# Expert rows gathered into two buffers, token norms moved into the self attention, and one-hot marks made eight at a time on three engines

**Trace summary.** One profiled execution on the slowest core, in us unless ns is written; L12 is line 12 of the kernel. 1 busy time (PEld: TensorE's weight loads), 2 busy tenths in 40 slices (PEclk: granted clock), 3 DMA queues, 4 the chain that ended last, 5 costly groups with the idle time before them and its releaser, 6 DMA issues. The chain is left out here.

```text
span 3162.8 us, 48552 instructions
## 1 busy us (share of the span) xinstructions
PE 2549.5 (81%) x16519; PEld 1666.4 (53%) x16613; DVE 1879.2 (59%) x3332; ACT 1481.4 (47%) x2039; POOL 790.8 (25%) x952
## 2 busy tenths in 40 slices
PE   1899899889899676599999576999955788777887
PEld 0666566666666453233333232555535666666766
DVE  5655656656555485488888365777756444444443
ACT  2645546546447132177777211666631333333332
POOL 2323323223323111111111111122230333333333
PEclk9999999999999787789999787999975788888888
DMA  4000000000000384443332022322202333343331
GB/s 95 15 1 13 13 0 13 0 13 7 0 0 1 87 242 139 132 117 96 106 95 70 25 77 92 79 74 70 70 26 80 116 105 111 104 112 107 95 108 46
DMA packets 178473, 217.58 MB, mean 69 GB/s; under 512 B 45295, under 2 KB 123376, under 8 KB 178320
## 3 DMA queue, kind: packets, MB, share of 16 engines
q1 hardware_dynamic: 162560, 181.16, 19.0%
q0 software_dynamic: 15760, 34.40, 4.5%
HBM read 156.68 MB, written 64.55 MB: 70 GB/s over the span
## 5 line engine op out<-in xcount | busy, mean ns | idle before, releaser
L1088 DVE TENSOR_REDUCE l_maxes<-l_ps 128x2 fp32r<-128x1024 f32 x256 | 311.3, 1221 | 64.6 <-PE l_ps L966 61.3
L1141 ACT ACTIVATE l_probs<-l_ps 128x1024 f32<-128x1024 f32 x256 | 258.1, 1022 | 92.2 <-PE l_ps L1005 91.8
L328 POOL TENSOR_TENSOR l_added_probs<-l_probs 128x384 f32<-128x384 f32 x128 | 133.6, 1043 | 621.6 <-ACT l_probs L567 621.6
L460 DVE TENSOR_REDUCE l_maxes<-l_ps 128x1 fp32r<-128x128 f32 (+3 forms) x512 | 214.8, 481 | 80.1 <-PE l_ps L675 77.2
L1088 DVE TENSOR_REDUCE sa_maxes<-sa_ps 128x2 fp32r<-128x1024 f32 (+3 forms) x256 | 203.9, 820 | 90.2 <-PE sa_ps L974 90.1
L697 PE MATMUL l_ps<-l_Q,l_K 128*128 128x256 f32 (+2 forms) x512 | 204.7, 400 | 8.8 <-DVE l_V L468 6.3
L1141 ACT ACTIVATE sa_probs<-sa_ps 128x1024 f32<-128x1024 f32 (+1 forms) x192 | 166.5, 881 | 90.7 <-PE sa_ps L1014 90.7
L438 DVE SCALAR_TENSOR_TENSOR l_K<-l_ps,l_bk,l_K 64x512 fp32r<-64x512 f32 x128 | 95.1, 743 | 184.7 <-ACT l_K L541 184.7
L567 ACT ACTIVATE l_probs<-l_ps 128x1280 f32<-128x1280 f32 x128 | 157.7, 1232 | 72.6 <-PE l_ps L699 72.6
L2374 POOL DMA_INDIRECT out_dram<-ex_acc,rt_put x76 | 83.2, 1095 | 416.6 <-DVE ex_acc L2535 399.2
L2463 ACT ACTIVATE ex_w_hi<-ex_raw 128x768 fp32r<-128x768 f32 x114 | 94.8, 834 | 190.1 <-PE ex_ps L2439 175.1
(11 more groups left out here) (371 smaller groups left out, 6556.1 us busy)
## 6 DMA issues: line engine op xcount, KB each, us to landing
ex_raw<-in_L_ffn_w_dram SPq DMA_DIRECT2D x171, 256.0 KB, 3.2
l_QS<-l_q SPq DMA_DIRECT2D x192, 64.0 KB, 2.2
l_KS<-l_k SPq DMA_DIRECT2D x192, 64.0 KB, 2.2
sa_QS<-sa_q SPq DMA_DIRECT2D x192, 64.0 KB, 2.2
l_v<-kv_V SPq DMA_DIRECT2D x8, 1024.0 KB, 4.3
l_V<-l_v SPq DMA_DIRECT2D x32, 256.0 KB, 2.6
sa_KS<-sa_k SPq DMA_DIRECT2D x192, 32.0 KB, 1.8
X<-in_x_dram SPq DMA_DIRECT2D x8, 512.0 KB, 3.9
```

The lines of the kernel that those rows point to most:

```text
L328: pool.tensor_tensor(added, probs[:, s, P:S], probs[:, s, COLS_AT[1]:COLS_AT[1] + S - P], ALU.add).then_inc(add_steps, 1)
L460: ins = dve.tensor_reduce(maxes[:, h % 2, qt:qt + 1], ps[:, at:at + (qt + 1) * P], AX, ALU.max)
L1088: dve.tensor_reduce(self.maxes[:, n % 3, slot:slot + HALF + 1:HALF], ps[:, to:to + 2 * BANK].rearrange("p (e m) -> p e m", e=2)[:, :, off: ...
L1141: act.activation(self.probs[:, n % 4, :, to:to + w], ps[:, at:at + 2 * BANK].rearrange("p (e m) -> p e m", e=2)[:, :, 0:w], ACT.Exp, scale ...
```

**Old kernel.**

| | us |
|---|---|
| time, median of 3 runs | 3164.12 (3163.83 to 3167.68) |
| the profiled execution's own time | 3164.84 |
| its span | 3162.8 |
| TensorE busy (share of the span) | 2549.5 (81%) |
| VectorE busy | 1879.2 (59%) |
| ScalarE busy | 1481.4 (47%) |
| GpSimd busy | 790.8 (25%) |
| from 2468 us to the end (the 19 tiles): TensorE busy of 692 us | 546.2 |

**Computes.**

```python
x = x + _attention(_rmsnorm(x, g1), wq, wk, wv, wo)
x = x + _moe(_rmsnorm(x, g2), gate, w1, w2, w3)

def _moe(x, gate, w1, w2, w3):
    xf = x.reshape(-1, D)                                  # 4096 x 256
    probs = jax.nn.softmax(xf @ gate, axis=-1)             # 4 experts
    w, idx = jax.lax.top_k(probs, TOP_K)                   # 2 of 4
    w = w / jnp.sum(w, axis=-1, keepdims=True)
    comb = jnp.einsum('nk,nke->ne', w, jax.nn.one_hot(idx, 4))
    for e in range(4):
        h = jax.nn.silu(xf @ w1[e]) * (xf @ w3[e])         # 768 wide
        out = out + comb[:, e:e + 1] * (h @ w2[e])
    return out.reshape(B, S, D)
```

**Modification.** The row gathers alternate between two buffers, each with its own semaphore; the loop on GpSimd issues stores, then the sums of the next tile, then the rows of the one after. The norms of seven of the eight batches are computed inside the self attention phase: statistics on VectorE, roots and scaling on GpSimd; the last batch is done as before at the start of the expert phase. The marks of one round (8 of them) are made by two VectorE operations with broadcast operands, one ScalarE and one GpSimd operation. Some tiles move into the space of X, which is free by then. The places where TensorE turns a tile and where VectorE picks its shares and adds its sums are not changed.

```diff
@@ expert phase, GpSimd
             def take_rows(j):
-                if j >= 1:
-                    pool.wait_ge(x_turned, j)
-                    pool.wait_ge(picked_ready, j)
-                for t in range(TT):
-                    pool.indirect_dma_start(taken[:, t, :], None, rows, offset(route.take, j, t)).then_inc(row_ld, 16)
+                if j >= Routing.SLOT_TILES:
+                    return
+                if j >= 2:
+                    pool.wait_ge(x_turned, j - 1)
+                    pool.wait_ge(picked_ready, j - 1)
+                for t in range(RT):
+                    pool.indirect_dma_start(taken[:, j % 2, t, :], None, rows, offset(route.take, j, t)).then_inc(row_ld[j % 2], 16)
...
             take_rows(0)
+            take_rows(1)
+            take_sums(0)
             for j in range(Routing.SLOT_TILES):
-                if j + 1 < Routing.SLOT_TILES:
-                    take_rows(j + 1)
-                take_sums(j)
                 put_sums(j)
+                take_sums(j + 1)
+                take_rows(j + 2)
@@ expert phase, TensorE
             def turn(j):
-                pe.wait_ge(row_ld, 16 * TT * (j + 1))
+                pe.wait_ge(row_ld[j % 2], 16 * RT * (j // 2 + 1))
@@ self attention, VectorE, in add(i, t)
+                k = TT * i + t
+                if 0 <= k - 2 < NORMED:
+                    dve.wait_ge(stats_taken, k - 1)
+                    dve.bn_aggr(norm.mean_var[:, k - 2, :], norm.stats[:, k - 2, :]).then_inc(var_ready, 1)
+                if 0 <= k - 1 < NORMED:
+                    dve.wait_ge(heads.x_added, k)
+                    dve.bn_stats(norm.stats[:, k - 1, :], XP[:, (k - 1) * D:k * D]).then_inc(stats_taken, 1)
@@ self attention, GpSimd, in the loop over steps
+                if heads.projection_at(n - 1):
+                    i, t = heads.projection_at(n - 1)
+                    if i >= 1 and t == 1:
+                        norm.root(pool, i - 1, var_ready, TT * i, square_steps, 3 * (i - 1), rstd_ready)
+                    if i >= 1 and t == 2:
+                        pool.wait_ge(rstd_ready, i)
+                        pool.wait_ge(sums_made, TT * i)
+                        for k in range(TT * (i - 1), TT * i):
+                            norm.scale(pool, XP, k, scaled)
@@ expert phase, TensorE, logits
         for i in range(B):
-            pe.wait_ge(self.scaled, TT * (i + 1))
+            if i == B - 1:
+                pe.wait_ge(self.scaled, TT)
@@ marks: VectorE
-            for k in range(8):
-                g, j = 4 * r + k // 2, k % 2
-                dve.tensor_scalar(self.in_lane[:, r % 2, k, :], self.lanes[:, :], self.lo[:, g, j:j + 1], None, ALU.is_equal)
-                dve.tensor_scalar(self.in_column[:, r % 2, k, :self.COLS], self.columns[:, :], self.hi[:, g, j:j + 1],
-                                  self.lane_1[:, 0:1], ALU.is_equal, ALU.mult)
-                ins = dve.tensor_scalar(self.in_column[:, r % 2, k, self.COLS:], self.columns[:, :], self.hi[:, g, j:j + 1],
-                                        float(g), ALU.is_equal, ALU.mult)
+            dve.tensor_tensor(self.hit[:, r % 2, :, :], self.columns[:, :].unsqueeze(1).to_broadcast([P, 8, self.COLS]),
+                              hi.unsqueeze(2).to_broadcast([P, 8, self.COLS]), ALU.is_equal).then_inc(self.hit_ready, 1)
+            dve.tensor_tensor(self.in_lane[:, r % 2, :, :], self.lanes[:, :].unsqueeze(1).to_broadcast([P, 8, P]),
+                              lo.unsqueeze(2).to_broadcast([P, 8, P]), ALU.is_equal).then_inc(self.marked_dve, 1)
+    def pool_marks(self, pool):
+        for r in range(self.G // 4):
...
+            pool.tensor_tensor(self.in_column[:, r % 2, :, 1, :], self.hit[:, r % 2, :, :],
+                               group.unsqueeze(2).to_broadcast([P, 8, self.COLS]), ALU.mult).then_inc(self.marked_pool, 1)
+    def act_marks(self, act):
+        for r in range(self.G // 4):
...
+            act.activation(self.in_column[:, r % 2, :, 0, :], self.hit[:, r % 2, :, :], ACT.Copy,
+                           scale=self.lane_1[:, 0:1]).then_inc(self.marked_act, 1)
```

More of the change, by code:

```diff
@@ L1922, in _, with phase_self_attention @@
             pipeline(dve, B, body)
-def phase_self_attention(nc, X, XP, consts, out, w_o, parts):
+def phase_self_attention(nc, X, XP, norm, consts, out, w_o, parts):
     identb, identr, neg_ident, pick, cut = (consts[n] for n in ("identb", "identr", "neg_ident", "pick", "cut"))
@@ L1934, in phase_self_attention @@
         sums_made, written = sem("sums_made"), sem("written")
+        half_set, stats_taken, var_ready = sem("half_set"), sem("stats_taken"), sem("var_ready")
+        square_steps, rstd_ready, scaled = sem("square_steps"), sem("rstd_ready"), sem("scaled")
+        NORMED = TT * (B - 1)
         stack.callback(sem.clear)
@@ L1961, in _ @@
         def _(pool):
+            pool.memset(norm.minus_half[:, :], -0.5).then_inc(half_set, 1)
             heads.set_keys(pool)
+            pool.wait_ge(half_set, 1)
             def add_both(i, t, nth_sum):
@@ L1975, in _ @@
                     heads.scale_z(pool, g)
+                if heads.projection_at(n - 1):
[7 more added lines that the diff above has]
+                            norm.scale(pool, XP, k, scaled)
+            pool.wait_ge(scaled, NORMED)
         @block.tensor
@@ L1994, in add, with __init__, sb, root @@
                 dve.tensor_tensor(yt, yt, heads.ps[:, heads.OUT:heads.OUT + D], ALU.add).then_inc(heads.x_added, 1)
-            heads.dve_program(dve, add)
-class Routing:
-    SLOT_TILES = 2 * B + 3
-    COLS = SLOT_TILES * TT
-    def __init__(self, nc, stack, sem, ps):
+                k = TT * i + t
[5 more added lines that the diff above has]
+                    dve.bn_stats(norm.stats[:, k - 1, :], XP[:, (k - 1) * D:k * D]).then_inc(stats_taken, 1)
+            heads.dve_program(dve, add)
+class TokenNorm:
+    def __init__(self, nc, stack):
+        def sb(name, shape):
+            return stack.enter_context(nc.sbuf_tensor("tn_" + name, shape, F32))
+        G = B * TT
+        self.stats, self.mean_var = sb("stats", [P, G, 6]), sb("mean_var", [P, G, 2])
+        self.square, self.rstd, self.minus_half = sb("square", [P, G]), sb("rstd", [P, G]), sb("minus_half", [P, G])
+    def root(self, pool, i, var_ready, vars_before, steps, steps_before, rstd_ready):
+        at = slice(TT * i, TT * (i + 1))
+        mean, var, square = self.mean_var[:, at, 0], self.mean_var[:, at, 1], self.square[:, at]
+        pool.wait_ge(var_ready, vars_before)
+        pool.tensor_tensor(square, mean, mean, ALU.mult).then_inc(steps, 1)
+        pool.wait_ge(steps, steps_before + 1)
+        pool.tensor_tensor(square, square, var, ALU.add).then_inc(steps, 1)
+        pool.wait_ge(steps, steps_before + 2)
+        pool.tensor_scalar(square, square, RMS_EPS, None, ALU.add).then_inc(steps, 1)
+        pool.wait_ge(steps, steps_before + 3)
+        pool.tensor_tensor(self.rstd[:, at], square, self.minus_half[:, at], ALU.pow).then_inc(rstd_ready, 1)
+    def scale(self, engine, XP, g, scaled):
+        row = XP[:, g * D:(g + 1) * D]
+        engine.tensor_scalar(row, row, self.rstd[:, g:g + 1], None, ALU.mult).then_inc(scaled, 1)
+class Routing:
+    ROWS = 512
+    RT = ROWS // P
+    SLOT_TILES = 2 * B * S // ROWS + 3
+    COLS = SLOT_TILES * RT
+    def __init__(self, nc, stack, sem, ps, free):
         def sb(name, shape, dt=F32):
@@ L2020, in __init__ @@
         self.run = sb("run", [P, 2, G // 2 + G, E])
-        self.at512, self.over = sb("at512", [P, B]), sb("over", [P, E, B])
+        self.MOST = B * S // self.ROWS
+        self.at_tile, self.over = sb("at_tile", [P, self.MOST]), sb("over", [P, E, self.MOST])
         self.tiles = sb("tiles", [P, 3, 2 + E])
@@ L2031, in __init__ @@
         self.lanes, self.columns = sb("lanes", [P, P], BF16), sb("columns", [P, self.COLS], BF16)
+        self.group_no, self.group = sb("group_no", [P, G, 2], I32), sb("group", [P, G, 2], BF16)
         self.lane_no, self.lane_1 = sb("lane_no", [P, 1], I32), sb("lane_1", [P, 1])
-        self.in_lane, self.in_column = sb("in_lane", [P, 2, 8, P], BF16), sb("in_column", [P, 2, 8, 2 * self.COLS], BF16)
+        self.in_lane, self.in_column = sb("in_lane", [P, 2, 8, P], BF16), sb("in_column", [P, 2, 8, 2, self.COLS], BF16)
+        self.hit = sb("hit", [P, 2, 8, self.COLS], BF16)
         self.id_1, self.id_0, self.empty = sb("id_1", [P, self.COLS]), sb("id_0", [P, self.COLS]), sb("empty", [P, self.COLS])
@@ L2044, in __init__ @@
         self.comb_ready, self.experts_known = sem("rt_comb_ready"), sem("rt_experts_known")
-        self.marked, self.gathered, self.listed = sem("rt_marked"), sem("rt_gathered"), sem("rt_listed")
+        self.hit_ready = sem("rt_hit_ready")
+        self.marked_dve, self.marked_pool, self.marked_act = sem("rt_marked_dve"), sem("rt_marked_pool"), sem("rt_marked_act")
+        self.gathered, self.listed = sem("rt_gathered"), sem("rt_listed")
```

(150 more changed lines are left out.)

10 lines of the change are left out of this document (4 added, 6 removed).

**Predicted.** The prediction took TensorE's wait for gathered rows, issued by GpSimd behind stores and sums, as the limit: 3164 + 109 - 14 - 16 + 3 = 3246 us, predicted as 3245 us, range 3205 to 3285.

**Effect.** The kernel now needs 3.3% more time.

The changed kernel takes 3270.72 us (median of 4 runs, 3269.66 to 3275.47) against 3165.84 us for the kernel before (4 runs, 3163.83 to 3167.68). The ratio is 1.0334 with a 95% interval of 1.0316 to 1.0352: slower by 3.3%. The profiled executions have spans of 3267.5 and 3162.8 us, 104.7 us apart.

What follows compares the result with a forecast made beforehand.

Steps and rivals of the forecast that it cites:

- the tiles: Expert stage: TensorE idles about 6.4 us more for each of 17 tiles, 109 us.
- the routing: Before the tiles: seven batches normed earlier save about 14 us of TensorE idling, wide mark operations save 16 us.
- Two tiles ahead: GpSimd's loop: rows j+2 still follow store j and are turned in tile j+1, so a second buffer brings no earlier issue.
- Four gathers in front: GpSimd's loop: four sum gathers now stand ahead of the row gathers, 5.1 us at the row gathers' pace.
- The sums' wait for the landing of the stores: GpSimd: sum gathers issued directly behind the stores may wait 0 to 5 us for them, estimated 1.3 us.
- the wait per tile: TensorE before a tile's turn: about 6.4 us more idle time for each of 17 tiles.
- the way to the other side: Rows behind the sums meet emptier queues, land sooner and tiles keep their length: 3137 us; chance of faster 0.08.
- The earlier logits: Expert phase start: with seven batches normed earlier, about 14 of the 15 us TensorE idles during VectorE's norms go.
- The marks: Routing on VectorE: marking falls from 35 us to about 19 us, so 16 us go.
- the 19 us for eight rounds of two operations on VectorE: Marking: two wide VectorE operations a round should need about 19 us in place of 35.
- The norms inside the attention: Self attention phase: norms computed there cost perhaps 3 us.

**Why the prediction was right.**

The prediction was 3245 us, with a range of 3205 to 3285; the time is 3270.72 us. Direction and mechanism were right. The terms missed on one side: the tiles were to lose 109 us and lost 127.8 us, the routing was to gain 30 us and gained 23.8 us. The misses add up and do not cancel: the measured loss of 105 us is larger than the 82 us that the terms gave, and the range held it.

**The main cause.** The change moved the gathers of the expert rows behind the gathers of the sums in GpSimd's program, while TensorE still turns a tile at the same point. From the last store of a tile to the last row gather 12.87 us pass in place of 5.13, TensorE's idle time before the turns grew from 145.6 to 274.8 us, and the 19 tiles take 127.8 us more. With the two gathers exchanged again and all else kept, the kernel took 3141.55 us, 129.2 us less. With the new order alone in the old kernel, with one buffer, it took 3293.08 us against 3162.41 us.

**"Two tiles ahead" is the index, not the time.** The prediction said that the rows of tile j+2 are still issued after the stores of tile j, and so in tile j+1, where they are turned. That is what the trace shows: the idle time came 18 times in both kernels. A second buffer lets a gather start earlier only if its issue stands earlier in the program of the engine that issues it.

**Four gathers in front, 5.1 us a tile: right.** They took 5.08 us.

**The sums' wait for the landing of the stores: mis-sized.** The prediction put 1.3 us on it, from bounds of 0 to 5. It was 53.1 us over 18 tiles, 2.95 us each. Of that 0.30 us passes ahead of any gather, so the stores cost about 2.65 us a tile. Seventeen times the 1.35 us that were missing is 23 us, and the wait for rows grew by 20 us more than the 109 us predicted (129.2 us), so this is the whole miss in the tiles. The prediction had read the old kernel's single wait of 1.7 us as that of a gather issued 6.4 us behind the last store. It was that of the last tile, where no row gathers stand between the stores and the sums:

```profile
3137.76 0.99 POOL L2368 DMA_INDIRECT ex_acc<-out_dram,rt_take  x1 [1.67 <-DMA out_dram<-ex_acc,rt_put]
```

So the old kernel did show a gather directly behind its stores, but in a tile beside which no weights were being loaded any more (the last load was issued at 3089.4). In the new kernel too the wait is 1.7 us in the last two tiles, and 2.75 to 3.34 us in the other 16. That the weight loads make the difference is likely but not shown. In the other tiles of the old kernel the row gathers filled the wait with useful work. A gather that had no need to wait for a store was held by one that had, because both stand in one program in order. The Trainium skill says the same of the issuing side: in "DMA: Bandwidth & Descriptors", section "Anatomy of one DMA — SWDGE (gpsimd) path", it states that a semaphore wait takes place on the issuing sequencer before the dispatch, and that the DMA engines only consume their queues. The trace agrees: GpSimd stands for 3.04 us ahead of a sum gather, and the row gathers come after it.

**In all, the wait per tile: 1.2 us too small.** Predicted were 6.4 us for each of 17 tiles. The last row gather came 7.76 us later on average and the measured wait grew by 129.2 / 17 = 7.6 us, so hardly anything came back by a quicker landing of the rows. The prediction had named that as the way to the other side, 3137 us if the tile kept its length, and it did not happen.

**The routing: right in kind, too large.** The earlier logits were to bring 14 us and brought 13.2: TensorE's first transposes began 16.1 us after the start of the expert phase before (2370.28 - 2354.18) and 2.9 us after (2358.04 - 2355.14). The marks were to bring 16 us; from the first of them to the first row gather 36.3 us went by before (2417.93 to 2454.26) and 25.7 us after (2406.06 to 2431.76), so 10.6 us. The step that failed is the 19 us for eight rounds of two operations on VectorE, which rested on no row: a round took 2.84 us, and the marks took 22.9 us in all (2406.06 to 2428.93); one of the two operations took about 1.78 us beside GpSimd's multiply and 0.79 us without it. The norms inside the attention were to cost 3 us, a guess without a row as well, and cost 3.7 us.

**What the change could have bought.** With the row gathers ahead of the stores the kernel with two buffers took 2972.86 us, and the old kernel with its single buffer 2993.13 us. TensorE's idle time was there to be had, 145.6 us of it in the old kernel; with the early gathers only the 13.4 us before the first tile were left. It hung on the place of one line in GpSimd's loop, not on the second buffer.

**What to carry to other kernels.**

In these kernels an indirect gather was early only when its issue stood early in the issuing engine's program. Read from the trace where the issue lies and where the consumer needs the data, and let a gather that waits for nothing stand ahead of the operations that wait. Before adding a buffer, see when the present one is free; here it was free 19 us ahead of the stores in a tile of 26.8 us, and moving the issue there was worth 169 us with one buffer (3162.41 to 2993.13 us). A wait that shows almost nothing in a profile may be hidden by the work in front of it: here it went from 1.7 to 53.1 us when that work was moved behind it.

**What the runs showed that was not expected.**

**The clock gives something back only when the stops go.** In the tiles TensorE's busy time was 548.17 us in the kernel before and 543.91 us after, though its stops grew from 7.81 to 15.45 us on average: the longer stops cost no more afterwards than the shorter ones. In the stop ahead of the turn at 2767.25 the granted clock falls to 0.50, its lower level of 1.2 GHz; it is still 0.50 from 2767 to 2769 and is 1.00 from 2771 on. The eight transposes of this turn take 1.97 us, and 1.03 us in the kernel with its rows ahead of the stores, which does not stop there. From the start of a turn to the third up product behind it 13.0 us pass after a stop in the kernel before, 12.9 us in the kernel after, and 10.7 us without a stop (means of the 17 turns), so slow running costs some 2.2 us a stop, 37 us in all. With the stops gone the same 2888 matmuls were busy for 503.77 us, 40 us less than in the kernel after, and the granted clock was 0.99 in place of 0.82. The profiles of these two kernels are 295.7 us apart: from the first turn on there are 262.6 us less of waiting for rows and 40 us less of busy time, and the first turn itself came 7.4 us later in the faster one (2449.79 against 2442.38); the expert phase began 6.9 us later in that profile.

**VectorE and GpSimd seem to take turns in the marks.** `rt_hit` and `rt_in_lane` are VectorE's two operations of a round, `rt_in_column` on POOL is GpSimd's multiply. The timeline of the kernel after, from the first mark on:

```profile
2406.06 0.79 DVE L2297 TENSOR_TENSOR rt_hit<-rt_columns,rt_hi 128x608 bf16<-128x608 bf16 x1
...
2407.90 1.79 DVE L2297 TENSOR_TENSOR rt_hit<-rt_columns,rt_hi 128x608 bf16<-128x608 bf16 x1
...
2409.61 1.21 DVE L2299 TENSOR_TENSOR rt_in_lane<-rt_lanes,rt_lo 128x1024 bf16<-128x1024 bf16 x1
...
2409.77 2.11 POOL L2309 TENSOR_TENSOR rt_in_column<-rt_hit,rt_group 128x608 bf16<-128x608 bf16 x1 [0.73 <-DVE rt_hit L2297]
2410.75 1.78 DVE L2297 TENSOR_TENSOR rt_hit<-rt_columns,rt_hi 128x608 bf16<-128x608 bf16 x1
```

The first of these `rt_hit` operations, with no GpSimd work beside it, took 0.79 us at 2406.06; the seven others, beside GpSimd's multiply, took about 1.78 us. The one at 2407.90 has no semaphore to wait for, since the program waits only from the third round on. GpSimd's 2.11 us begin while VectorE's 1.21 us operation runs and end at 2411.88, and `rt_hit` ends 0.65 us after that: in time the three look as if they ran one after the other, and a round takes 2.84 us where VectorE alone would need 2.0. The Trainium skill, "SBUF — State Buffer", section "SBUF: two separate sides", states that a VectorE operation with two SBUF inputs and a GpSimd operation that reads SBUF exclude each other for the whole instruction, whichever comes first. These durations agree with it; no run tried the multiply on another engine, so it is read from one trace and not shown by an experiment.
